# Reordering the weight conversions, the first loads and the first projections of an attention and ternary feed-forward kernel

**Profiler page.** The page is one execution under the profiler, slowest core; times in us unless marked ns, Lnnn a source line. Parts: engine busy times, 40 slices in busy tenths (PEclk is TensorE's granted clock), DMA queues, the critical chain, the costliest instruction groups (busy, mean ns, idle before and its releaser), DMA issues.

```text
span 1852.2 us, 27384 instructions; the slowest of 8 cores (1847.1 to 1852.2 us)
## 1 busy us (share of the span) xinstructions
PE 1683.2 (91%) x8252; PEld 651.4 (35%) x8252; DVE 973.2 (53%) x1359; ACT 1369.5 (74%) x1491; POOL 118.9 (6%) x132
## 2 busy tenths in 40 slices
PE   3689999958998779999999999999999999999999
PEld 1244445422233222333333333333333333333334
DVE  4675888547597787333267432257522146721233
ACT  2556777437978788778888788888888878788750
POOL 1011212100000000100100000000000000000000
PEclk9899999988999899999999999999999999999999
DMA  9965564996654356112200010200020020230047
GB/s 244 234 227 171 195 238 142 284 303 208 223 161 124 105 168 194 59 50 81 92 9 1 28 39 27 97 12 4 27 94 27 26 94 4 80 69 24 12 135 240
DMA packets 62434, 210.77 MB, mean 114 GB/s; under 512 B 6260, under 2 KB 22644, under 8 KB 58584
## 3 DMA queue, kind: packets, MB, share of 16 engines
q1 hardware_dynamic: 41592, 155.15, 26.5%
q0 software_dynamic: 14176, 41.29, 7.7%
q10 hardware_dynamic: 6528, 12.58, 2.1%
HBM read 167.72 MB, written 49.68 MB: 117 GB/s over the span
## 4 chain that ended last, share of the span: by engine, by line
PE 66%; DVE 11%; DMA 8%; issue 8%; ACT 5%; SPq 1%; DVEq 0%; ACTq 0%; POOL 0%; POOLq 0%
PE pw L1173 23%; PE pw L1161 14%; PE pw L1235 12%; PE pw L1210 9%; ACT ptw L696 3%; DMA xbuf<-wupT 3%; PE pw L1281 3%; PE pw L1094 2%; DMA qwT_sb<-qwT 2%; DMA xbuf<-x_rot 2%; DVE stat L761 1%; DVE cacc L806 1%; DVE stat L762 1%; DVE denb L931 1%; PE pw L1120 1%
## 5 line engine op out<-in xcount | busy, mean ns | idle before, releaser
L696 ACT ACTIVATE ptw<-pw 128x1024 bf16<-128x1024 f32 x1024 | 985.8, 1030 | 250.8 <-PE pw L1163 249.9
L1173 PE MATMUL pw<-ptw,kvw 128*128 128x512 bf16 x2048 | 554.0, 387 | 12.7 <-DVE rawb L926 7.5
L1161 PE MATMUL pw<-qg,kvw 64*128 64x512 bf16 x1024 | 360.3, 384 | 39.5 <-ACT ptw L696 24.7
L1163 PE MATMUL pw<-qg,kvw 64*128 64x512 bf16 x1024 | 365.5, 389 | 0.0
L1235 PE MATMUL pw<-wdn,hT 128*128 128x512 fp8e4 x1024 | 268.8, 381 | 6.2 <-DVE stage L998 5.1
L1210 PE MATMUL pw<-xf,wup 128*128 128x512 bf16 x1024 | 250.4, 382 | 17.5 <-DVE stage L998 17.2
L1173 PEld LDWEIGHTS pw<-ptw,kvw 128*128 128x128 bf16 x2048 | 153.6, 98 | 269.7 <-issue 169.7
L1161 PEld LDWEIGHTS pw<-qg,kvw 64*128 64x128 bf16 x1024 | 90.3, 93 | 369.2 <-issue 356.0
L1015 DVE SCALAR_TENSOR_TENSOR twb<-pw,r2t,twb 128x512 f32<-128x512 f32 x32 | 24.0, 751 | 275.3 <-PE pw L1235 274.4
L998 DVE COPY stage<-pw 128x512 f32<-128x512 f32 x128 | 86.8, 687 | 130.4 <-PE pw L1210 129.7
L1210 PEld LDWEIGHTS pw<-xf,wup 128*128 128x128 fp8e4 x1024 | 99.6, 98 | 143.3 <-issue 28.5
(11 more groups left out here) (91 smaller groups left out, 1341.5 us busy)
## 6 DMA issues: line engine op xcount, KB each, us to landing
xbuf<-x_rot SPq DMA_DIRECT2D x15, 2048.0 KB, 11.1
twb<-wdnT SPq DMA_DIRECT2D x60, 512.0 KB, 4.4
xbuf<-wupT SPq DMA_DIRECT2D x32, 512.0 KB, 10.6
twb<-wupT SPq DMA_DIRECT2D x32, 512.0 KB, 4.5
vp_sc<-vst POOLq DMA_DIRECT2D x16, 768.0 KB, 10.2
kvw<-vp_sc SPq DMA_DIRECT2D x7, 1536.0 KB, 13.2
kt_sc<-kst POOLq DMA_DIRECT2D x16, 512.0 KB, 5.8
twb<-x_rot SPq DMA_DIRECT2D x16, 512.0 KB, 4.2
```

Source lines behind the costliest of these rows:

```text
L696: s.activation(PTW[n % NPT][:, :], pW[n % 2][:, :], AF.Exp, bias=0.0, scale=SCALE).then_inc(a_e, 1)
L1161: t.matmul(pW[n % 2][:, 0:QTS], k_tile[0:64, kc * 128:(kc + 1) * 128], q_tile[0:64, col:col + QTS], start=True, stop=True)
L1163: t.matmul(pW[n % 2][:, 512:512 + QTS], k_tile[64:128, kc * 128:(kc + 1) * 128], q_tile[64:128, col:col + QTS], start=True, stop=True).the ...
L1173: ins = t.matmul(pAV[hd][:, 0:QTS], vg[(blk // NQT) % 2][:, c + hd * 64:c + hd * 64 + 128], PTW[n % NPT][:, hd * 512:hd * 512 + QTS], star ...
```

**Timings so far.**

| | before |
|---|---|
| median of 3 runs | 1858.32 us |
| profiled execution, its own time | 1853.72 us |
| its span on the slowest core | 1852.2 us |
| PE (TensorE) busy | 1683.2 us, 91% |
| ACT (ScalarE) busy | 1369.5 us, 74% |
| DVE (VectorE) busy | 973.2 us, 53% |
| PE busy in 0 to 46 us and 69 to 92 us | 13.77 and 9.95 us |
| PE busy in 370 to 417 us | 27.14 us |

**Computes.**

```python
xn = _layernorm(x)                       # x: 2 x 8192 x 1024, float32
q = xn @ q_w.T + q_b
xd = depthwise_conv(xn, conv_w, stride=2, padding=1) + conv_b    # 4096 rows
k, v = xd @ k_w.T + k_b, xd @ v_w.T + v_b
att = softmax(q_h @ k_h.T / 8)           # 16 heads of 64 columns
x = x + (att @ v_h) @ out_w.T + out_b + ffn(xn)

def _ternary_linear(x, w):
    alpha = mean(abs(w))
    w_t = sign(w) * (abs(w) > 0.5 * alpha)
    return (x / (rms(x) + 1e-8)) @ w_t.T
def ffn(x):                              # 1024 -> 4096 -> 1024
    return _ternary_linear(gelu(_ternary_linear(x, w_up)), w_down)
```

**Modification.** The up-projection's 32 conversions run ahead of the 28 weight sums that are left, and the down-projection's 32 after them; the jobs begin in cycle 10 instead of 1. The first unit's diagonals (r1) are built in cycle 0 instead of 2, and their matmuls are dealt from cycle 5. The first threshold is made before the up-projection, the second after it. The loads of the next head pair are issued in cycle 45 of 64 instead of 33. In the front end the first loads are chained (the second unit's rows after the first half of the query weights, the third unit's after the key weights, the value weights after the fourth unit), and the order of projections becomes Q0, Q1, K0, Q2, Q3, V0, with the engines' lists reordered to match.

```diff
-FRONT = ([("Q", 0), ("Q", 1), ("K", 0), ("V", 0), ("Q", 2), ("Q", 3)]
+FRONT = ([("Q", 0), ("Q", 1), ("K", 0), ("Q", 2), ("Q", 3), ("V", 0)]
...
 NFRONT, NTB = 36, 3
-JOB_AT = NFRONT * [-1]
-_at = 1.0
-for _j in range(NFRONT, 2 * NTERN):
-    if 38 <= _at % (CPB * NQT) < 44:
-        _at += 44 - _at % (CPB * NQT)
-    JOB_AT.append(int(_at))
-    _at += 2.0 if _j == NTERN - 1 else 1.3 if _j < NTERN + 8 else 1.2
+STREAM = [*range(NTERN, NTERN + 32), *range(NFRONT, NTERN), *range(NTERN + 32, 2 * NTERN)]
+PLACE = {j: k for k, j in enumerate(STREAM)}
+JOB_AT = {j: -1 for j in range(NFRONT)}
+_at = 10.0
+for _j in STREAM:
+    if 50 <= _at % (CPB * NQT) < 54:
+        _at += 54 - _at % (CPB * NQT)
+    if _j == NTERN + 32:
+        _at += 2
+    JOB_AT[_j] = int(_at)
+    _at += 1.2 if _j >= NTERN else 1.25
+LAST_JOB = JOB_AT[2 * NTERN - 1]
 UP_TILE = [(t % 8) * 4 + t // 8 for t in range(32)]
 
 
 
-WORK = [("r1", 0, 0, NB), ("thr", 0, 0, 1), ("thr", 0, 1, 1)]
+WORK = [("r1", 0, 0, NB), ("thr", 0, 0, 1)]
 for _u in range(NOWN):
     WORK += [("up", _u, fc, G) for fc in range(FG)]
+    if _u == 0:
+        WORK.append(("thr", 0, 1, 1))
...
-                ready = JOB_AT[32 * i + 31] + 1
+                ready = JOB_AT[63] + 1 if i else 5
             elif kind == "r1":
-                ready = 4
+                ready = 5
...
+        e.wait_ge(d_w[0], 16)
...
+                e.wait_ge(d_w[2], 16)
...
-            k = j - NFRONT
+            k = PLACE[j]
             if k >= NTB:
-                if j < NTERN + NTB:
-                    e.wait_ge(v_abs, j - NTB + 1)
+                user = STREAM[k - NTB]
+                if user < NTERN:
+                    e.wait_ge(v_abs, user + 1)
                 else:
-                    e.wait_ge(v_tern, j - NTB - NTERN + 1)
+                    e.wait_ge(v_tern, user - NTERN + 1)
...
-            if c % (CPB * NQT) == 33 and c // (CPB * NQT) + 1 < G:
+            if c % (CPB * NQT) == 45 and c // (CPB * NQT) + 1 < G:
...
         for h in range(2):
+            if h == 1:
+                e.wait_ge(d_x[1], 16)
             e.dma_start(out=bass.AP(qwT, h * 512, [[G * D, 128], [D, G], [1, 512]]),
                         in_=qwT_in[:, h * 512:(h + 1) * 512].rearrange("(g p) c -> p g c", p=128)
                         ).then_inc(d_w[h], 16)
-        e.wait_ge(d_x[1], 16)
-        for i, (src, t) in enumerate(((kwT_in, kwT), (vwT_in, vwT))):
-            e.dma_start(out=bass.AP(t, 0, [[G * D, 128], [D, G], [1, D]]),
-                        in_=src[:, :].rearrange("(g p) c -> p g c", p=128)).then_inc(d_w[2 + i], 16)
+        e.dma_start(out=bass.AP(kwT, 0, [[G * D, 128], [D, G], [1, D]]),
+                    in_=kwT_in[:, :].rearrange("(g p) c -> p g c", p=128)).then_inc(d_w[2], 16)
...
-        for u in range(4):
-            shifted(u)
-        store_fm(("K", 0), kt_sc, 0)
+        shifted(0)
+        shifted(1)
+        e.wait_ge(d_x[0], 16)
+        e.dma_start(out=bass.AP(vwT, 0, [[G * D, 128], [D, G], [1, D]]),
+                    in_=vwT_in[:, :].rearrange("(g p) c -> p g c", p=128)).then_inc(d_w[3], 16)
+        store_fm(("K", 0), kt_sc, 0, [0])
+        shifted(2)
+        store_fm(("K", 0), kt_sc, 0, [1])
+        shifted(3)
...
+        s.wait_ge(d_small, SMALL)
+        for i in range(4):
+            out_fm(("Q", 0), i, qb_sb)
+        store_queries(0, 0)
         rstd(1)
         for a in range(NB):
             norm_rows(1, a)
-        s.wait_ge(d_small, SMALL)
-        rstd(2)
+        for i in range(4, G):
+            out_fm(("Q", 0), i, qb_sb)
+        store_queries(0, 1)
         for i in range(G):
-            out_fm(("Q", 0), i, qb_sb)
             if i < 4:
-                norm_rows(2, i)
-            else:
-                left_tap(0, i - 4)
-            if i % 4 == 3:
-                store_queries(0, i // 4)
-        rstd(3)
-        for i in range(G):
+                left_tap(0, 2 * i)
+                left_tap(0, 2 * i + 1)
             out_fm(("Q", 1), i, qb_sb)
-            if i < 4:
-                left_tap(0, 4 + i)
-            else:
-                norm_rows(3, i - 4)
             if i % 4 == 3:
                 store_queries(1, i // 4)
-        rstd(4)
         for i in range(G):
             out_fm(("K", 0), i, kb_sb)
+            if i == 1:
+                rstd(2)
+            if 2 <= i < 6:
+                norm_rows(2, i - 2)
+        rstd(3)
+        for a in range(NB):
+            norm_rows(3, a)
+        for i in range(G):
+            out_fm(("Q", 2), i, qb_sb)
             left_tap(1, i)
-            if i % 2 == 0:
-                norm_rows(4, i // 2)
+            if i % 4 == 3:
+                store_queries(2, i // 4)
+        for i in range(G):
+            out_fm(("Q", 3), i, qb_sb)
+            if i == 2:
+                rstd(4)
+            if 3 <= i < 7:
+                norm_rows(4, i - 3)
+            if i % 4 == 3:
+                store_queries(3, i // 4)
         rstd(5)
         for i in range(G):
             out_rows(0, i)
             if i < 4:
                 norm_rows(5, i)
-        rstd(6)
-        for u in (2, 3):
-            for i in range(G):
-                out_fm(("Q", u), i, qb_sb)
-                if i < 4:
-                    norm_rows(4 + u, i)
-                if i % 4 == 3:
-                    store_queries(u, i // 4)
-            rstd(5 + u)
+            elif i == 4:
+                rstd(6)
+            if i >= 4:
+                norm_rows(6, i - 4)
+        rstd(7)
...
         evacuate(1)
-        for a in range(NB):
-            stats(2, a)
-        shift(2)
         for g in range(G):
             conv(0, g)
-            if g < 4:
-                stats(3, g)
-            if g == 4:
-                shift(3)
-        for a in range(NB):
-            stats(4, a)
-        shift(4)
+        for u in (2, 3):
+            for a in range(NB):
+                stats(u, a)
+            shift(u)
         evacuate(2)
         evacuate(3)
         for g in range(G):
             conv(1, g)
-            if g < 4:
-                stats(5, g)
-            if g == 4:
-                shift(5)
+            if g >= 4:
+                stats(4, g - 4)
+        shift(4)
+        for a in range(NB):
+            stats(5, a)
+        shift(5)
         evacuate(4)
         for a in range(NB):
             stats(6, a)
+        shift(6)
         evacuate(5)
-        shift(6)
-        for u in (7, 8, 9):
-            for a in range(NB):
-                stats(u, a)
-            if u < 9:
-                shift(u)
+        for a in range(NB):
+            stats(7, a)
+        shift(7)
         for n in range(1, NGR - 1):
             for g in range(G):
                 if 2 * n + 4 < NU:
                     evacuate(2 * n + 4 + g // NB, [g % NB])
                 conv(n + 1, g)
+                if n == 1 and g in (3, 7):
+                    for a in range(NB):
+                        stats(8 + g // 4, a)
+                if n == 1 and g == 3:
+                    shift(8)
...
+            if jj % 32 == 0:
+                v.wait_ge(v_thr, wi + 1)
             if jj == 0:
-                v.wait_ge(v_thr, 2)
+                v.wait_ge(v_xf, G)
...
-                if c == (2 if u == 0 else END["dn", u - 1, 2]):
+                if c == (0 if u == 0 else END["dn", u - 1, 2]):
...
+            keys(n)
+            if n == 0:
                 turn(2)
                 turn(3)
-            if n == 1:
                 queries(2)
                 queries(3)
-            keys(n)
...
-            for wi in range(2):
+            def threshold(wi):
                 t.wait_ge(v_asum, wi + 1)
                 t.matmul(bank("thr", 0, wi)[:, 0:1], ones_sq[:, :], asum[:, NTERN + wi:NTERN + wi + 1],
                          start=True, stop=True).then_inc(p_f, 1)
                 yield
+
+            yield from spread_r1(0)
+            yield from threshold(0)
...
+                if u == 0:
+                    yield from threshold(1)
```

More of the change, by code:

```diff
@@ L107, in lay_out @@
     for c in range(NCYC):
-        for _ in range(1 if c % CPB < 3 or c < JOB_AT[-1] else 2):
+        for _ in range(1 if c % CPB < 3 or c < LAST_JOB else 2):
             if wait_sq and wait_sq[0][0] <= c:
@@ L121, in lay_out @@
             elif kind == "dn0" and u == 0:
-                ready = JOB_AT[-1] - 7
+                ready = LAST_JOB - 7
             elif kind == "ss":
@@ L443, in sp_program @@
         for c in range(NCYC):
-            for j in range(NFRONT, 2 * NTERN):
+            for j in STREAM:
                 if JOB_AT[j] - 5 == c or (c == 0 and JOB_AT[j] < 5):
                     weight_tile(j)
-            if c % (CPB * NQT) == 33 and c // (CPB * NQT) + 1 < G:
+            if c % (CPB * NQT) == 45 and c // (CPB * NQT) + 1 < G:
                 pair(c // (CPB * NQT) + 1)
@@ L451, in sp_program @@
                     unit_rows(u)
-            if c == JOB_AT[-1] + 1:
+            if c == LAST_JOB + 1:
                 rows_of_x(0)
```

(11 more changed lines are left out.)

**Predicted.** The prediction took TensorE to bound the kernel over most of its length (1683.2 of 1852.2 us busy). From 1858 us it subtracted 16 (attention's start), 2 (conversions ahead) and 12 (front end): 1828 us, range 1808 to 1850.

**Effect.** About level: a run takes 0.38% less time than it did.

The changed kernel takes 1850.17 us (median of 12 runs) beside 1856.09 us of the kernel before (12 runs): ratio 0.9962, interval 0.9946 to 0.9979.

The account below looks back on a forecast made before the run.

Parts of the forecast that it names:

- the front end: Before attention: chained loads and reordered projections gain 12 of TensorE's 39.7 us of waits for transposed rows and query weights.
- The start of attention: First attention cycles: TensorE's 21.6 us wait for the first unit's diagonals shrinks to about 5 us, about 16 us gained.
- The conversions ahead: In attention: bringing the 32 conversions and up-projection forward gains little by itself, 0 to 5 us, entered as 2.
- The strongest way to the other side: Front end: partly empty DMA rings and moved statistics starve transposes by 40 us; it ends 30 us later, 1870 us; slower 0.05.

**Why the prediction was wrong: VectorE's work paced the front end.**

The kernel became 6 us faster (1856.09 to 1850.17 us, ratio 0.9962, interval 0.9946 to 0.9979). The forecast, 1858 - 16 - 2 - 12 = 1828 us, lies 28 us below the time before, and had given an outcome within 0.5% a chance of 0.07. The cause of the gain is the beginning of attention: its first sixteen cycles (a cycle is two exponentials on ScalarE) fell from 57.2 to 43.7 us on the median core. The step that failed is the front end (the rows' normalizing, transposing, filtering and projecting ahead of attention), which the forecast gave 12 us: with the attention part of the change alone, and the old front end, the kernel took 1849.27 us (ratio 0.9970, 0.9953 to 0.9986), the same gain. Attention, given 18 us, was sized too high as well: 10.4 us by the trace.

- **The start of attention, forecast 16 us: the mechanism was right and the size too high.** The wait before the first row-scale matmul fell from 21.6 to 8.9 us, not to 5, and the first sixteen cycles by 13.5 us. The forecast took a front sum that ended at 400.2 us for VectorE's last one; in the kernel before, the last of the 36 starts at 408.4 us, and the diagonals stand behind it. In the changed kernel, too, they come right behind the last front sum, at 414.6 us on its slowest core. With the diagonals in cycle 0 alone the kernel did not change (ratio 1.0003, 0.9987 to 1.0018): half of the wait moved to the copies at the end of the sixteenth cycle, 10.5 us, because VectorE first did weight sums, one of which stood 8.12 us for its load. With the diagonals in cycle 0 and the jobs begun in cycle 10, in the old order, those cycles took 44.6 us. So the earlier diagonals are not enough, and with the later jobs they are; the later jobs alone were not tried.
- **The conversions ahead, forecast 0 to 5 us: not contradicted.** The slow stretch only moved: between 463 and 509 us the changed kernel makes 25 exponentials instead of 49, between 602 and 648 us 47 instead of 24. After the sixteenth cycle it takes 1347.3 us to the last exponential instead of 1344.4, so 2.9 of the 13.5 us go back. With the earlier diagonals and later jobs but the old order of jobs, attention took 1393.2 us instead of 1390.5; this is 2.7 us in one profile each, other small parts of the change are in it, and the kernels' times don't separate it.
- **The front end, forecast 12 of 39.7 us of waits: this step failed.** The prediction counted TensorE's waits for transposed rows and query weights as time that an earlier load could return. The wait for the query weights did go, 11.7 us on the median core, but the waits for transposed rows and for ScalarE's normalized rows grew by 3.2 and 5.3 us; on the slowest core the three were 57.8 us and became 61.6. TensorE did get ahead: the keys of the second group (a group is 1024 rows, two units) started 18.2 us earlier (median core, 161.9 to 143.7 us). By the fourth group's keys 1.4 us of it was left (231.7 and 230.3 us). The work that paces this stretch is VectorE's, and the change took none of it away; it only put the statistics of two units, 13.6 us, behind the point that TensorE now reached sooner. On the slowest core VectorE came to the statistics of unit 13 (in the seventh group) at 237.06 us, after 235.45 before. When 16 half-row statistics, 10 us of VectorE, were left out of the changed kernel, attention started 10.8 us earlier and the kernel took 1835.82 us (ratio 0.9910, 0.9888 to 0.9932); left out of the kernel before, they brought 5.1 us of the start (ratio 0.9971, 0.9950 to 0.9993). Putting the statistics of units 8 and 9 ahead of the second group, with all the work kept, left the start where it was (383.7 and 382.4 us). The Trainium skill, page "Perfetto Trace Analysis", section "Optimization Strategies", says that when the matmul engine waits for others one should "optimize those engines that are blocking the critical path"; these runs agree, one to one in the changed kernel and by half in the kernel before.
- **The strongest way to the other side** named the right engine, VectorE with its statistics, but held that their place behind the convolutions would starve the transposes by 40 us. About 17 us of the lead of 18 were lost, and moving the statistics of units 8 and 9 back did not return them: the amount of VectorE's work decided, not the place.

What stays open is why 10.4 us of attention in the profiled runs became 6 us of the kernel's time. The cores' starts of attention spread from 377.8 to 393.7 us in the profiled run of the changed kernel and from 380.5 to 389.0 in that of before, and the slowest core sets the time; but over the runs behind the ratios this explains little. There, with the attention part alone, the span of the median core fell by 6.9 us (1847.6 to 1840.7, mean over the runs) and that of the slowest by 5.8 (1853.1 to 1847.3). So most of the difference seems to lie between the one profiled run of each kernel and the average of its runs. The old front end with the new attention part spread as widely, from 380.4 to 397.2 us, so the new front end is not shown to be the spread's cause; what is was not tried.

**What to carry to other kernels.**

Before counting an engine's waits as gain, follow the engine that it waits for to the same point of the program in both versions: if that engine sets the pace and its list holds the same work, a lead of the waiting engine is lost again, as it was here. When one entry of VectorE's list was moved forward here, half of TensorE's wait for it passed to the next entry that stood behind the same loads (21.6 us became 10.9 and 10.5), so look at what comes next in that list before taking the whole wait as won.

**What was not expected of the hardware.**

Some of TensorE's waits cost more than their own length. TensorE's timeline of the changed kernel, 40 to 250 us:

```profile
123.85 0.61 PE L1104 MATMUL pt<-ident_sb,nbuf 128*128 128x128 bf16 x8 [1.98 <-ACT nbuf L600]
124.30 1.89 PE L1148 MATMUL pw<-vwT_sb,xdT 128*128 128x512 bf16 x8
...
126.47 1.89 PE L1148 MATMUL pw<-vwT_sb,xdT 128*128 128x512 bf16 x8
131.76 0.63 PE L1104 MATMUL pt<-ident_sb,nbuf 128*128 128x128 bf16 x8 [3.40 <-DVE xnT L821]
132.20 3.58 PE L1148 MATMUL pw<-vwT_sb,xdT 128*128 128x512 bf16 x8
```

After a wait of 3.40 us the next eight matmuls took 3.58 us instead of 1.89, about the ratio of 1.2 to 2.4 GHz, so the wait cost 1.7 us more; the granted clock was 1.00 from 126 to 128 us and 0.50 from 132.2 to 135.6, and from 162 to 185 us, with the wait of 7.52 us in it, it was 0.83. The Trainium skill, page "TensorE: Matmul & The Clock Gate", section "What's actually happening", says that the engine falls to the lower clock when it idles; the trace agrees. Not every wait did this: after the one of 1.98 us the next eight took 1.89. Whether the same idle time costs more in several waits than in one was not measured.
